# Giving up sixty unread matrix products in the sub-head attention of an eight-core kernel

**Profile.** The page is one execution under the profiler, slowest core; times in us unless marked ns, Lnnn a source line. Parts: engine busy times, 40 slices in busy tenths (PEclk is TensorE's granted clock), DMA queues, the critical chain, the costliest instruction groups (busy, mean ns, idle before and its releaser), DMA issues.

```text
span 241.5 us, 3388 instructions; the slowest of 8 cores (238.5 to 241.5 us)
## 1 busy us (share of the span) xinstructions
PE 198.3 (82%) x1112; PEld 136.6 (57%) x1112; DVE 185.2 (77%) x429; ACT 112.0 (46%) x233; POOL 70.3 (29%) x81
## 2 busy tenths in 40 slices
PE   8888979899989887799969987599876049978974
PEld 3656857896757474668756886354542014543443
DVE  5887899688987646556799477987858998989780
ACT  2884766584713665584444473254224203134321
POOL 4044499765320103143645564110021000110000
PEclk9887999999999999999997999679999858999999
DMA  4998000000000000000000000000000000000000
GB/s 115 240 299 292 6 3 1 0 3 0 0 3 1 1 3 0 0 1 3 1 0 0 3 0 0 3 0 0 1 1 3 0 0 0 0 0 0 0 23 24
DMA packets 4130, 6.22 MB, mean 26 GB/s; under 512 B 528, under 2 KB 2960, under 8 KB 4112
## 3 DMA queue, kind: packets, MB, share of 16 engines
q1 hardware_dynamic: 4112, 6.00, 8.6%
HBM read 5.74 MB, written 0.26 MB: 25 GB/s over the span
## 4 chain that ended last, share of the span: by engine, by line
DVE 23%; PE 16%; issue 7%; ACT 4%; POOL 2%; POOLq 0%; DVEq 0%; ACTq 0%
PE bank L1286 4%; PE bank L1578 3%; PE bank L1342 3%; DVE diff_value_products L1486 2%; DVE diff_products L1440 2%; DVE diff_a L1494 2%; DVE diff_scores L1447 2%; DVE moe_gated L624 2%; DVE moe_act L634 2%; PE bank L94 2%; POOL moe_act_lo L651 1%; ACT fp_hq_turned L1334 1%; DVE fp_hq L1125 1%; DVE fp_h_power L1111 1%; DVE fp_h_v L1108 1%
## 5 line engine op out<-in xcount | busy, mean ns | idle before, releaser
L651 POOL TENSOR_TENSOR moe_act_lo<-moe_act,moe_act_hi 128x256 fp32r<-128x256 f32 (+1 forms) x53 | 48.8, 929 | 64.4 <-ACT moe_act_hi L645 64.3
L1578 PE MATMUL bank<-keep 128*128 128x512 bf16 x209 | 55.9, 412 | 11.0 <-DVE diff_value_products L1486 10.0
L612 ACT ACTIVATE moe_gelu<-bank,small 128x256 f32<-128x256 f32 (+1 forms) x53 | 28.2, 533 | 27.3 <-PE bank L96 27.1
L1578 PEld LDWEIGHTS bank<-keep 128*128 128x128 bf16 x209 | 21.1, 104 | 34.9 <-DVE diff_value_products L1486 10.6
L94 PE MATMUL bank<-moe_xh,fc1h 128*128 128x256 f32 (+1 forms) x106 | 35.7, 337 | 6.2 <-issue 2.0
L624 DVE SCALAR_TENSOR_TENSOR moe_gated<-bank,small,moe_gelu 128x256 f32<-128x256 f32 (+1 forms) x47 | 26.0, 554 | 13.1 <-ACT moe_gelu L612 12.3
L96 PE MATMUL bank<-moe_xl,fc1h 128*128 128x256 f32 (+1 forms) x106 | 34.3, 324 | 0.0
L95 PE MATMUL bank<-moe_xh,fc1l 128*128 128x256 f32 (+1 forms) x106 | 34.2, 323 | 0.0
L645 ACT ACTIVATE moe_act_hi<-moe_act 128x256 fp32r<-128x256 f32 (+1 forms) x53 | 24.9, 474 | 16.0 <-DVE moe_act L634 15.9
L634 DVE SCALAR_TENSOR_TENSOR moe_act<-moe_gated,small,bank 128x256 f32<-128x256 f32 (+1 forms) x47 | 25.8, 554 | 4.3 <-issue 1.5
L94 PEld LDWEIGHTS bank<-moe_xh,fc1h 128*128 128x128 f32 x106 | 20.4, 193 | 12.8 <-issue 9.8
(11 more groups left out here) (238 smaller groups left out, 345.4 us busy)
## 6 DMA issues: line engine op xcount, KB each, us to landing
load_fc<-in_fc1T SPq DMA_DIRECT2D x2, 640.0 KB, 10.1
load_attn<-in_attnW SPq DMA_DIRECT2D x1, 576.0 KB, 12.5
ret_rope<-in_rope SPq DMA_DIRECT2D x1, 512.0 KB, 11.2
load_fc<-in_fc2T SPq DMA_DIRECT2D x1, 448.0 KB, 11.2
load_fc<-in_fc1T SPq DMA_DIRECT2D x1, 384.0 KB, 6.1
fp4w_gate_up<-in_wgu SPq DMA_DIRECT2D x1, 384.0 KB, 9.9
load_fc<-in_fc2T SPq DMA_DIRECT2D x1, 320.0 KB, 10.4
X<-in_x SPq DMA_DIRECT2D x2, 128.0 KB, 2.4
```

What stands on the lines that cost most here:

```text
L612: act.activation(self.GS[:, g % self.GATES, 0:u.w], self.g_bank(g), ACT.Gelu, bias=self.env.b1[:, u.slot, 1:2]).then_inc(self.gelu_done, 1)
L651: pool.tensor_tensor(self.AL[:, g % self.RING, 0:w], self.A[:, g % self.ACTS, 0:w], self.AH[:, g % self.RING, 0:w].bitcast(F32), ALU.subtr ...
L1578: pe.matmul(self.env.banks[bank][:, 0:4 * P].rearrange("p (k n) -> p k n", k=4), ident, ident.unsqueeze(1).to_broadcast([P, 4, P]), start= ...
```

**Starting point.**

| | before |
|---|---|
| time, median of 3 runs (lowest to highest) | 241.92 us (241.59 to 242.06) |
| profiled execution: time, span of the slowest core (core 2) | 243.3 us, 241.5 us |
| spans of the eight cores | 238.5 to 241.5 us |
| mean granted TensorE clock of the cores (1 is full) | 0.943 (core 2) to 0.963 |
| TensorE busy, matmuls | 198.3 us (82%), 1112 instructions |
| VectorE busy | 185.2 us (77%), 429 instructions |
| ScalarE busy | 112.0 us (46%) |
| unread products (line 1578) | 209, 55.9 us busy, 412 ns mean |

**Computes.**

```python
x = x + 0.5 * moe(layernorm(x))            # 15 experts, top 3, and a shared one
x = x + retention(layernorm(x))
x = x + 0.5 * moe(layernorm(x))
x = x + 0.5 * fp4_ffn(x)                   # blockwise four-bit quantize, silu gate
x = x + sub_head_attention(layernorm(x))
x = x + 0.5 * fp4_ffn(x)

def sub_head_attention(x):                 # per token: heads attend to heads
    q, k = rotary(x @ Wq), rotary(x @ Wk)  # 8 heads x 2 sub-heads of 8
    v = (x @ Wv)                           # 8 heads of 16
    attn_j = softmax(q_j @ k_j.T / 8**0.25) @ v        # j = 1, 2; over the 8 heads
    a = attn_1 - lam * attn_2
    a = a * rsqrt(mean(a * a) + eps) * ln_w + ln_b
    return (a * (1 - LAMBDA_INIT)) @ Wo
```

**Change tried.** Five groups of unread products leave TensorE's program: the sixteen ahead of `fp4.pe_turn_h(1)`, the four between the two rows' projections, the thirty ahead of the first row's `pe_turn_a`, the two ahead of its `pe_out`, and the eight behind it. Two waits that stood beside them leave too. The wait on `a_done` with its twelve products ahead of the second row's `pe_turn_a`, and all later ones, stay. No other engine's program is touched.

```diff
         fp4.pe_down(pe, 0)
-        self.pe_keep(pe, 5, 16)
         fp4.pe_turn_h(pe, 1)
         fp4.pe_down(pe, 1)
         diff.pe_turn(pe, 0)
         diff.pe_project(pe, 0)
-        self.pe_keep(pe, 5, 4)
         diff.pe_turn(pe, 1)
         diff.pe_project(pe, 1)
-        pe.wait_ge(diff.pv_done, 1)
-        self.pe_keep(pe, 5, 30)
         diff.pe_turn_a(pe, 0)
-        self.pe_keep(pe, 5, 2)
         diff.pe_out(pe, 0)
-        self.pe_keep(pe, 5, 8)
-        pe.wait_ge(diff.added, 1)
         pe.wait_ge(diff.a_done, 2)
         self.pe_keep(pe, 5, 12)
         diff.pe_turn_a(pe, 1)
```

**After the run.** Slower: a run takes 1.4% more time than it did.

The changed kernel took 247.31 us (median of 4 runs, 246.60 to 247.91), beside 241.99 us (median of 4, 241.59 to 244.75) for the kernel before. The comparison's ratio is 1.0139 with a 95% interval of 1.0079 to 1.0199: slower, by about 3.4 us. Now and then an execution of any kernel shows a lower granted clock on the cores of one die and takes longer; such runs are counted in the medians but not in the ratios.

A forecast was written before the change was run, and what follows sets the result against it. The prediction took a chain of waits mostly through VectorE, not TensorE's amount of work, to bound this stretch. It added 2.0 us (of a possible 3.0) for half-clock work to 241.9, giving 243.9 us, range 242.0 to 245.4.

The forecast's parts named there:

- No gain from less work: First row's four-bit stage to second row's output: none of the sixty products precedes a waiting consumer; removal gains about nothing.
- The clock falls in the new rest: Without the sixteen, TensorE rests from about 172.9 to 176.83 us; its clock falls to half between 175 and 179.
- What then runs at half clock: Row 1's down products and first projection half add 1.6 us, turnings 0.4 and 0.2, projection 0.8; 2.0 of 3.0 taken.
- the early return: Around the first projection: denser half-speed work may bring the clock back by then, so 2.0 us of a possible 3.0.
- The later groups are hidden: Without the thirty, the first attention output runs at half clock, hidden by VectorE's 2.3 us sum.
- Up to 1 us late, about covered: The twelve kept products may start slow and end up to 1 us later; VectorE's other work covers about that.
- The base of the sum and the range: Whole kernel: 241.9 us before plus 2.0 us gives 243.9 us, range 242.0 to 245.4.
- The rival, that 3.9 us would be too short a rest: Slowest core's clock stays up, VectorE's chain unchanged, time stays 241.8 us; chance within 0.2% given as 0.14.

**Why the prediction held, and where it missed.**

The main cause of the slower time is the granted clock of TensorE. Sixteen of the sixty unread products filled most of the 3.9 us in which VectorE quantizes the second row's tile, ahead of TensorE's turning (transposing) of that tile. Without them the clock fell to 0.50 on all eight cores, so the down products behind the turning took 2.90 us where they had taken 1.58, and on seven of the eight cores the first projection of the attention took 2.92 to 2.93 us where it had taken 1.56; VectorE waited for both. That added 2.0 to 2.8 us on every core. With the sixteen given up alone the ratio to the kernel before was 1.0117 (1.0039 to 1.0195); with them put back, and the other 44 products gone, it was 1.0004 (0.9953 to 1.0055).

- **No gain from less work:** right in effect. TensorE issued 60 products fewer and no column of VectorE's stages became shorter. The reason given, that none of the sixty stands ahead of a waiting consumer, holds for the sixteen but not for the thirty ahead of the first row's output. In the kernel before, the tile to be turned there was ready at 204.55 us (204.13 plus 0.42) and TensorE, still in the thirty, turned it only at 205.21 (core 2):

```profile
204.13 0.42 DVE L1517 TENSOR_TENSOR diff_a_normed<-diff_a,diff_rms_inv 128x256 f32<-128x256 f32 x1
...
205.21 0.38 PE L1524 MATMUL bank<-ident,diff_a_normed 128*128 128x128 f32 x2
...
207.93 0.41 DVE L1546 TENSOR_TENSOR X<-X,bank 128x256 f32<-128x256 f32 x1
```

  With the 44 gone and the sixteen back it was turned 0.06 us after it was ready (202.59 and 202.65 us). Nothing came of the 0.6 us because VectorE takes the first row's output only behind its 2.29 us sum for the second row (the addition of line 1546).
- **The clock falls in the new rest:** right. I gave 175 to 179 us from the slowest core of the kernel before; it fell at 177.8 on the slowest core of the changed kernel. Two times of earlier falls were misread on the way: 0.95 and 0.68 in windows of 1 us, with the clock at 1.00 or 0.50, put the falls at 190.9 and 153.4 us, not at 190.95 and 153.7; the rest of some 4.5 us that I took from the first stays.
- **What then runs at half clock:** the right instructions, but the size was taken too low. I added up 3.0 us for a clock that stays low through the projection, and took 2.0 in the thought that the dense half-speed work would bring it back ahead of the projection. (Without the projection's last 0.8 us my terms gave 2.2, not 2.0.) On the two cores whose clock was low all through, the stretch from the quantized tile to the attention's first products grew by about 2.76 us: 0.50 for the turning and the copies behind it (I had 0.4), 1.32 for the down products and the projection's 0.73 (1.6 and 0.8), 0.21 for the turning of the normed rows (0.2). The step that failed is the early return. It came on one core of the profiled execution, which lost 2.03 us (7.33 against 5.30), and on three of eight in a second one; on the slowest core the clock was back only after 191 us, 13 us after its fall, and the stretch grew by 2.42 us, from 5.30 to 7.72.
- **The later groups are hidden:** right. With the sixteen back, the first row's output ran at half clock after a rest of 18.21 us, and the second row's addition followed the first's after 6.66 to 6.72 us, where the kernel before had 6.66 to 6.67. "Up to 1 us late, about covered" shows in the changed kernel only on its slowest core, with 6.88.
- **The base of the sum and the range:** too simple. I added 2.0 us to 241.9 us, the median of three runs, and set the top at 245.4. By the ratio of 1.0139 the change costs 3.4 us, which lands at 245.3, just below the top; a second timing gave 1.0093, 2.3 us. But the medians, 247.31 and 246.81 us, lie above the top. The base is not one number: in 18 of 33 runs of the kernel before the slowest core stood 2.1 us or more above the median of the eight, and those took 243.5 to 245.3 us, the others 241.4 to 242.3. The changed kernel took 244.2 to 245.2 us in its 4 runs without such a core and 246.4 to 247.9 in its 11 with one. Between like runs the medians are 2.8 and 2.4 us apart, which agrees with the local loss of 2.0 to 2.8. The first medians stood 5.3 us apart because the runs were not alike: the three behind 241.9 us lie in the range without a late core, and all four of the changed kernel had one. In the profiled executions of both kernels the late core has lost some 3 us within the first 60 us of the program, which the change does not touch (57.27 us against 54.27 on another core of the kernel before, at the retention's start). What brings the lag about was not tried.
- **The rival, that 3.9 us would be too short a rest:** false. With eight products put back the rest was 2.20 us, and seven of eight cores still lost the clock, some of them only behind the turning.

The Trainium skill, in "TensorE: Matmul & The Clock Gate", section "What's actually happening", says that "the default state is throttled, and activity releases the throttle", and gives the gate two states, 1.2 and 2.4 GHz. The traces here agree on the two levels: the clock stood at 0.50 or 1.00, and in windows of 1 us an average in between appears only where it changes.

**What to carry to other kernels.**

Unread products are priced by what comes behind them: ask for each group which product is the next on the path, how long the gap before it is, and whether another engine waits for it. Here 44 of 60 could go at no measured cost (ratio 1.0004, 0.9953 to 1.0055), since VectorE was the bound behind them, while the sixteen that looked idle were worth 2.0 to 2.8 us on every core. Filling half of the gap with eight products saved one core in eight and no time that could be measured (ratio 1.0118 to the kernel before), because the slowest core counts. And where a core is late in some runs and not in others, compare runs of the same kind: the medians of few runs were 5.3 us apart for a change that costs 2.4 to 2.8.

**What was unexpected of the hardware.**

The time from the last product to the fall of the clock differs much between cores that run the same program. On core 1 of the changed kernel the last product ended at 173.50 us (171.90 plus 1.60) and the clock fell near 177.8, 4.3 us later. On core 4 the last ended at 171.80 us (170.20 plus 1.60), and in the windows

```profile
172.00:173.00 1.00, 0.00 (x0) 0.00 (x0) 1.00 (x2) 0.11 (x1) 0.00 (x0) 1.00 0.00 0
173.00:174.00 1.00, 0.00 (x0) 0.00 (x0) 0.96 (x3) 0.00 (x0) 0.00 (x0) 0.74 0.00 0
174.00:175.00 1.00, 0.00 (x0) 0.00 (x0) 0.93 (x6) 0.00 (x0) 0.05 (x1) 0.50 0.00 0
```

it fell near 173.5 (0.74 is half a window at 1.00 and half at 0.50), only 1.7 us later. The return differs too: on core 3 it came at about 180.4 us, ahead of the projection, on core 1 after 191.

The prediction took one delay of about 4.5 us, seen once on one core, as typical. With this spread, a look at one core does not give the chance of a fall on eight. Why the cores differ was not tried.
